# First attention of an eight-core Flamingo block: one weight load on another queue, and a new order of its steps

### Which function is being tuned?

```python
x = x + tanh(g_xattn[0]) * _L0_xattn_ref(_layernorm(x), ctx_512, Wq, Wk, Wv, Wo, bo)
...
def _L0_xattn_ref(q, kv, Wq, Wk, Wv, Wo, bo):
    qh = (q @ Wq).reshape(B, N, 16, 64).transpose(0, 2, 1, 3)
    kh = (kv @ Wk).reshape(B, M, 16, 64).transpose(0, 2, 1, 3)
    vh = (kv @ Wv).reshape(B, M, 16, 64).transpose(0, 2, 1, 3)
    attn = softmax(einsum('bhnd,bhmd->bhnm', qh, kh) * 64 ** -0.5)
    out = einsum('bhnm,bhmd->bhnd', attn, vh).transpose(0, 2, 1, 3).reshape(B, N, 1024)
    return out @ Wo + bo
```

### What was edited?

The first half of the query weights is now loaded by SyncE's queue, as its third transfer: behind the tokens and the weights of the keys, ahead of the weights of the values. ScalarE's queue keeps the second half. All numbers of `FIRST_PLAN` are new. As sorted, TensorE's order at the start changes from

`turn_tokens, keys 0, keys 1, project 0, values 0, project 1, project 2, mask and scores 0, values 1, project 3, scores 1, transpose_probs 0`

to

`keys 0, turn_tokens, keys 1, project 0, project 1, mask and scores 0, project 2, values 0, values 1, scores 1, transpose_probs 0, project 3`.

On ScalarE the copy of keys 0 comes ahead of the copy of the tokens, the copy of keys 1 moves behind three copies of queries, and the tanh of the gates moves forward to the second group's probabilities. On VectorE the copy of the odd keys 1 moves ahead of the first minimum, and the bias moves forward. No instruction is added or taken away, the dummy products included.

```diff
--- before.py
+++ after.py
@@ -114,29 +114,29 @@
 
 FIRST_PLAN = {
 
-    "turn_tokens": (4750,),
-    "project_keys": (6300, 7156),
-    "project_values": (9614, 11509),
-    "project": (8400, 10228, 11081, 12000, 13091, 13538, 14672, 15935),
-    "mask": (11294, 12620, 13304, 14457, 14927, 16148, 17379, 18610),
-    "scores": (11295, 12621, 13305, 14458, 14928, 16149, 17380, 18611),
-    "transpose_probs": (12835, 14244, 15186, 16363, 17594, 18825, 19776, 21073),
-    "weigh_values": (13816, 15400, 16631, 17862, 19093, 20324, 21556, 22787),
-    "transpose_heads": (15828, 17273, 18290, 19521, 20966, 22154, 23215, 24018),
-    "output": (17059, 18397, 20752, 21287, 22261, 23322, 24125, 24713),
-    "copy_input": (5123,),
-    "copy_keys": (7433, 8289),
-    "copy_values": (11187, 12725),
-    "copy_qk": (9934, 11679, 11871, 13216, 14126, 15036, 16122, 17836),
-    "exponent": (12221, 13666, 14298, 15384, 16466, 17204, 18395, 19626),
-    "copy_probs": (13388, 14758, 15844, 16926, 18116, 19347, 20256, 21554),
-    "copy_heads": (16294, 17664, 18855, 20534, 21832, 22527, 23588, 24391),
-    "gates": (19026,),
-    "copy_odd_keys": (7433, 12096),
-    "minimum": (11871, 13197, 13881, 15034, 15504, 16725, 17956, 19187),
-    "invert_sums": (14511, 16095, 17326, 18557, 19788, 21019, 22251, 23482),
-    "divide_heads": (14724, 16308, 17539, 18770, 20001, 21232, 22464, 23695),
-    "bias": (23893,),
+    "turn_tokens": (8256,),
+    "project_keys": (7400, 8363),
+    "project_values": (11200, 11614),
+    "project": (9600, 10014, 10869, 13577, 14005, 15202, 16530, 17761),
+    "mask": (10654, 12466, 13790, 14987, 15574, 16850, 17981, 19205),
+    "scores": (10655, 12467, 13791, 14988, 15575, 16851, 17982, 19206),
+    "transpose_probs": (13321, 14774, 15888, 17065, 18324, 19548, 20544, 21668),
+    "weigh_values": (14346, 16102, 17333, 18564, 19795, 21026, 22258, 23489),
+    "transpose_heads": (16744, 18196, 19420, 20223, 21882, 22900, 23917, 24720),
+    "output": (18992, 20330, 21454, 22686, 23219, 24024, 24827, 25415),
+    "copy_input": (8863,),
+    "copy_keys": (8533, 11617),
+    "copy_values": (12573, 13427),
+    "copy_qk": (10334, 10548, 11445, 14656, 14828, 15778, 17064, 18295),
+    "exponent": (11947, 14196, 15000, 16160, 17407, 18466, 19376, 20328),
+    "copy_probs": (13918, 15460, 16620, 17867, 19098, 20049, 21025, 22149),
+    "copy_heads": (17235, 18926, 19836, 21303, 22427, 23273, 24290, 25093),
+    "gates": (15950,),
+    "copy_odd_keys": (8533, 9496),
+    "minimum": (11231, 13683, 14367, 15564, 16151, 17427, 18769, 19782),
+    "invert_sums": (15041, 16797, 18028, 19259, 20490, 21721, 22953, 24184),
+    "divide_heads": (15254, 17010, 18241, 19472, 20703, 21934, 23166, 24397),
+    "bias": (18439,),
 }
 SECOND_PLAN = {
 
@@ -402,6 +402,7 @@
 
             load(resid[:], t["x"], loaded["x"])
             load(wkv_a[0:CD, 0:INNER], t["wkv_a"][:, 0:INNER], loaded["ctx"])
+            load(wqo_a[:, 0, 0:HALF], t["wqo_a"][:, 0:HALF], loaded["wq_a"])
             load(wkv_a[0:CD, INNER:2 * INNER], t["wkv_a"][:, INNER:2 * INNER], loaded["wv_a"])
             load(wqo_a[:, 1, :], t["wqo_a"][:, INNER:2 * INNER], loaded["wo_a"])
             load(row[:], t["row"].partition_broadcast(P), loaded["row"])
@@ -948,7 +949,6 @@
 
             load(const[:, 0:P], t["const"][:, 0:P], loaded["ident"])
             load(ctx_t[0:CD, :], t["ctx_t"], loaded["ctx"])
-            load(wqo_a[:, 0, 0:HALF], t["wqo_a"][:, 0:HALF], loaded["wq_a"])
             load(wqo_a[:, 0, HALF:INNER], t["wqo_a"][:, HALF:INNER], loaded["wq_b"])
             attention(0)
             landed(act, "const")
```

### What does the profiler show before the change?

How to read it: one execution, slowest core, us unless ns; L and a number is a source line. 1 busy time by engine, 2 the same in 40 slices (tenths; PEclk the granted TensorE clock), 3 DMA queues, 4 the chain that set the end, 5 groups by cost and what they waited for, 6 DMA issues and landing times.

```text
span 242.5 us, 5320 instructions; the slowest of 8 cores (240.6 to 242.5 us)
## 1 busy us (share of the span) xinstructions
PE 232.3 (96%) x1522; PEld 184.6 (76%) x1522; DVE 151.7 (63%) x518; ACT 160.1 (66%) x543; POOL 95.4 (39%) x118
## 2 busy tenths in 40 slices
PE   8699989999999999999999999999999998999996
PEld 2488556888569885898668995798758984959995
DVE  5145379754997459953797549964599543535342
ACT  2187359964999559975799659995699763832210
POOL 4036059600897019900596008930299000000000
DMA  6999999999306000430007000060000000000000
GB/s 116 224 292 298 323 339 324 333 335 325 145 25 252 3 1 1 129 133 3 3 0 259 3 0 3 25 237 3 0 4 0 3 0 3 1 1 3 0 3 11
DMA packets 5999, 25.25 MB, mean 104 GB/s; under 512 B 828, under 2 KB 2172, under 8 KB 5330
## 3 DMA queue, kind: packets, MB, share of 16 engines
q1 hardware_dynamic: 5458, 24.29, 30.7%
q10 hardware_dynamic: 512, 0.61, 1.4%
HBM read 24.83 MB, written 0.07 MB: 103 GB/s over the span
## 4 chain that ended last, share of the span: by engine, by line
PE 55%; issue 22%; DVE 9%; POOL 8%; DMA 4%; ACT 1%; ACTq 0%; DVEq 0%; POOLq 0%
PE ps L587 8%; PE ps L627 7%; PE ps L761 6%; POOL rnorm L986 4%; DMA wqo_a<-in_wqo_a 4%; PE ps L604 4%; PE ps L556 4%; PE ps L530 4%; PE ps L661 4%; PE ps L771 3%; PE ps L479 3%; POOL rot_cos L979 2%; DVE rot_sin L1098 2%; PE ps L640 2%; PE ps L724 2%
## 5 line engine op out<-in xcount | busy, mean ns | idle before, releaser
L986 POOL TENSOR_TENSOR rnorm<-sumsq,minus_half 128x4 f32<-128x4 f32 x48 | 51.1, 1067 | 32.6 <-DVE sumsq L1105 32.4
L882 ACT ACTIVATE probs<-ps,row_min 128x128 f32<-128x128 f32 (+1 forms) x128 | 37.8, 362 | 1.6 <-DVE row_min L1133 1.3
L1133 DVE TENSOR_REDUCE row_min<-ps 128x2 f32<-128x256 f32 (+1 forms) x64 | 25.0, 392 | 17.0 <-PE ps L587 15.4
L971 POOL TENSOR_TENSOR rstd<-moments,minus_half 128x1 f32<-128x1 f32 x10 | 5.6, 556 | 76.1 <-DVE moments L1175 48.9
L587 PE MATMUL ps<-keys_t,queries_t 128*128 128x256 f32 x96 | 31.0, 404 | 0.0
L979 POOL TENSOR_TENSOR rot_cos<-rot_cos,rot_sin 128x256 f32<-128x256 f32 x42 | 30.3, 728 | 0.0
L530 PE MATMUL ps<-wqkv,x_shift_t 128*128 128x256 f32 x96 | 27.2, 386 | 0.2 <-DVE half_gate L1072 0.2
L872 ACT ACTIVATE keys_t<-ps 64x128 f32<-64x128 f32 x96 | 25.8, 269 | 0.6
L890 ACT ACTIVATE probs_t<-ps 128x256 f32<-128x256 f32 (+1 forms) x64 | 23.3, 383 | 3.8 <-PE ps L604 2.5
L627 PE MATMUL ps<-values,probs_t 128*128 128x65 f32 x192 | 25.8, 267 | 0.0
L627 PEld LDWEIGHTS ps<-values,probs_t 128*128 128x128 f32 x192 | 25.2, 191 | 0.7
(11 more groups left out here) (169 smaller groups left out, 451.4 us busy)
## 6 DMA issues: line engine op xcount, KB each, us to landing
wqkv<-in_wqkv SPq DMA_DIRECT2D x5, 1536.0 KB, 26.2
wqkv<-in_experts SPq DMA_DIRECT2D x8, 768.0 KB, 6.3
wo_w<-in_wo_w SPq DMA_DIRECT2D x6, 853.0 KB, 18.7
wqkv<-in_wqkv SPq DMA_DIRECT2D x2, 512.0 KB, 12.1
w_full<-in_w_full SPq DMA_DIRECT2D x6, 128.0 KB, 25.7
row<-in_row SPq DMA_DIRECT2D x1, 578.0 KB, 12.0
wkv_a<-in_wkv_a SPq DMA_DIRECT2D x2, 256.0 KB, 5.4
wqo_a<-in_wqo_a ACTq DMA_DIRECT2D x2, 256.0 KB, 10.6
```

Of the source, the lines that this page charges most:

```text
L882: act.activation(probs[:, n % 2, h, 0:keys], found, ACT.Exp, bias=row_min[:, n % 2, h:h + 1], scale=-1.0).then_inc(p_sb, 1)
L986: pool.tensor_tensor(rnorm[:, m % 2], sumsq[:, m % 2], minus_half[:], ALU.pow).then_inc(rn_sb, 1)
L1133: dve.tensor_reduce(row_min[:, n % 2], found, AX.X, ALU.min).then_inc(mn_sb, 1)
```

### How fast was the old version?

| | |
|---|---|
| median of 3 runs | 245.55 us (245.29 to 246.57) |
| profiled execution, its own time | 244.42 us |
| its span on the slowest core (core 3) | 242.5 us (cores: 240.6 to 242.5) |
| TensorE busy | 232.3 us, 96% of the span |
| ScalarE, VectorE, GpSimd busy | 160.1, 151.7, 95.4 us |
| chain of waits up to the first query product | DMA of the query weights, 1.75 to 11.64 us |
| last output product of the first attention | 27.69 us |
| first product of the first local layer | 31.15 us |

### Faster or slower?

Run time went up by 0.76%.

The changed kernel takes 246.66 us (median of 16 runs, 244.99 to 247.25 without one disturbed run); the kernel before, run beside it, 244.83 us. The ratio is 1.0076, with a 95% interval of 1.0048 to 1.0105: the change costs about 0.8%.

What follows compares the result with a forecast made beforehand. The start was bound by TensorE's wait for the query weights (11.64 us); queries near 10.4, less 0.15 given back, saved 1.05 us. Weighed about equally with no gain from a late clock, some 0.4 saved: 245.1 us, between 243.9 and 246.8.

Steps and rivals of the forecast that it cites:

- the start of a core with its clock up: TensorE's start: keys 0 from about 6.3 us, then transpose, eight dummies, keys 1, one dummy; queries near 10.4, 1.2 us earlier.
- The landing of the context: Before keys 0: the context lands at 1.2 + 5.1 = about 6.3 us, and keys 0 can begin.
- nothing changes behind the first query product: Behind the queries' start: the same products follow; 0.15 us given back for the copy of keys 1 (0.42 us) on ScalarE.
- I weigh the two about equally: TensorE's start: 1.05 us saved or no gain, about equally likely; likeliest sum some 0.4 us saved.
- clock up in time: TensorE's start: dummies at the higher clock, queries begin near 10.4 us, 1.05 us saved; weighed about equally with the other case.
- clock up late: TensorE's start: rise 3 us later, keys and some dummies at half speed, queries near 12 us; weighed about equally.
- no gain: The saving claimed if the clock rises 3 us later and the queries begin near 12 us.
- The prediction's own worst case: TensorE's start: clock rises near 11 us, keys 0 takes 1.9, six dummies 0.43 each, queries at 12.8; kernel 246.8 us.

### Why was the prediction wrong?

The forecast was a small gain, 245.1 us; the change costs 0.76%, 246.66 us, beside 244.83 for the kernel before.

**The main cause.** TensorE now does the first group of keys ahead of the transpose of the tokens, and that step carries eight dummy products. On each core TensorE is through with its nine start dummies at 5.2 us, waits for the context until 5.5 to 7.9 us, and then has the keys, the transpose, eight dummies and the second keys ahead of its first query product. On five of the eight cores of the profile after it does part of them with the clock down. With this swap alone, made to the kernel before, the time rose by 0.62%; with the swap alone taken out of the changed kernel the loss was gone (ratio 0.9989). The median core became 2.1 us slower (242.9 for 240.8 us). About half of that went when five more dummies filled the idle stretch and no clock fell (241.8), and the other half when the eight dummies behind the tokens were left out as well (240.8, for 240.6 of the kernel before beside it).

**Right: the start of a core with its clock up.** The prediction had the query weights land near 8 to 9 us on the other queue, and added the keys, the transpose, eight dummies, the second keys and a dummy behind the landing of the context: 4.1 us. The weights landed at 8.6 us on the slowest core. Core 3 took 3.85 us (6.77 to 10.62), and it had no wait for the query weights left. The landing of the context was taken from one core, near 6.3 us; over the eight cores of the profile after it lay at 5.5 to 7.9.

**Right: nothing changes behind the first query product.** The prediction gave back 0.15 us for the copy of the second keys in ScalarE's busy stretch. From the first query product to the first local layer, core 3 took 19.51 us before (11.64 to 31.15) and 19.43 after (10.62 to 30.05); nothing was given back.

**Wrong: "I weigh the two about equally".** This is the step that failed. The two cases, clock up in time (queries at 10.4 us) and clock up late (queries near 12), were averaged as if the kernel had one core. It has eight, and the slowest sets the time. In the profile after, three of eight cores had the clock up all through the start (queries at 10.50 to 10.74 us), four began the keys at half speed (1.99 us for 1.12; queries at 11.52 to 11.93), and one lost a clock that it had (13.45). That one core makes the 244.3 us. In 13 of 15 executions the slowest core recorded no such fall and still had a span of 243.1 to 245.2 us. With the swap alone, one such core was traced: context at 7.04 us, clock up at about 13.5, queries at 14.11, span 245.0. The chance that all eight keep the clock is small, and the slow case had to be the forecast. The late case was also priced too low: "no gain", though queries at 12 us are 0.4 us later than the 11.64 of before.

The prediction's own worst case had the right mechanism, a clock that rises only near 11 us with the keys and six dummies at half speed; core 4 had its keys in 1.99 us and six to seven of its dummies slow. That its 246.8 us lie 0.1 us from the measured time is in part luck: it stood on 245.55 us for the kernel before, which took 244.83 beside the change, so it meant a loss of 1.3 us where 1.8 was measured.

**Missed: a clock that has risen can fall again.** The prediction only asked when the clock first rises. On core 7 it had risen before 8 us, and 2.7 us without work ahead of that were followed by a granted clock of 0.50 from about 9.1 to 12.5 us. Eight dummies took 3.50 us for 1.89. This form is the rarer one in the changed kernel: the slowest core had a mean clock below 0.996 in 2 of 15 executions. That the clock counts, early or late, is shown by adding work: five more dummies at the start of the changed kernel, which shorten the idle stretch, made it about 1% faster (0.9977 for 1.0076 of the kernel before), and no core of 80 showed a low clock. How much the eight dummies add as mere work is not settled for the slowest core. Leaving them out of the changed kernel gave 1.0043 (1.0001 to 1.0086), but in four of those ten executions the slowest core was one of a pair of neighbours with a low mean clock, and in the one trace with such a pair that clock was lost at the end of the span (0.81 from 222 us on), not at the start; the other six have a median of 244.94 us, for 245.26 of the kernel before.

The Trainium skill, "TensorE: Matmul & The Clock Gate", Part 1, puts it so: "the default state is throttled, and activity releases the throttle", and says that the moment of the rise differs from run to run. The trace agrees that it differs: under one program, in one execution, four cores ran the first keys at the upper and four at the lower level.

**Missed: the moved transfer makes another one late.** The prediction took the query weights out of the way and put nothing in their place. The weights of the values, now one place further back in the queue, landed at 12.4 us on the slowest core with the transfer moved alone (issued at 2.35, 10.01 us under way), and TensorE stood idle for 3.3 us until then; that kernel was 0.61% slower than before. In the changed kernel the late start hides it: no core waits for these weights. With the token step put back ahead of the keys, the queries began at 9.03 to 9.56 us on all cores and the ratio was still 0.9989; five cores then waited for the values' weights, the slowest of them longest (1.76 us). The Trainium skill, "DMA: Bandwidth & Descriptors", "Issuing engines are not separate DMA queues", says that transfers issued from different engines share the same 16 DMA engines. The traces agree as far as they go: the DMA share of core 3 was 0.86 to 1.09 in each stretch of two microseconds from 2 to 12 us before, and 0.74 to 1.09 after, which leaves little room for a transfer to come earlier without another coming later.

**Missed: which core sets the time before.** The one profile before showed a slowest core that waited for the query weights (2.05 us). Five of its eight cores began their queries at 9.21 to 9.78 us, with 0.92 us of waiting at most, and had little to gain from earlier weights. Over 25 executions of that kernel, the slowest core had a low mean clock in 18. None of these has a trace, so where the clock fell in them is not known.

### What carries over to other kernels?

Dummy products that keep TensorE's clock up belong where TensorE would stand idle, ahead of a wait; a step that carries them must not be moved behind the wait, and the order of the real work is not all that a plan moves. When a chance event per core (a clock, a late transfer) enters a sum and the slowest of eight cores is the metric, forecast the bad case, not the mean. When a load is moved up, ask which one moves down and what waits for that next. And before a small ratio is put down to the part that was changed, look where in the span the slowest cores lost their time.

### What did the runs show of the hardware that was not expected?

- The granted clock fell to 0.50 in an idle stretch of TensorE, or when TensorE was at work again behind it. In the changed kernel TensorE was idle for 2.71 us up to 7.91 us, and the clock fell at about 9.1 us. With the moved transfer alone it was idle for 3.29 us up to 12.49, and the clock fell at about 11.4 (0.61 on average from 11 to 13 us). With the token step put back ahead of the keys it was idle for 1.76 us up to 12.73, and the clock fell at about 12.6 (0.79 on average from 12 to 13 us). A fall did not always follow: core 3 of the kernel with five more dummies at the start stood idle for 1.92 us and kept the clock, and so did core 2 with the moved transfer alone behind 2.09 us.
- A pause as short as 0.29 us behind 4 us of dummies (core 4 after) went with a clock that came up only near 10 us; with no pause, on cores 3, 5 and 7 of the kernel before, dummies issued from 5.2 us reached the upper level within about 1.3 us (eight took 2.43 to 2.56 us, for 1.89 at the upper level). That the pause is the cause is not shown: three cores after paused for 1.45 to 1.68 us and ran the keys behind it at the upper level.
- The granted clock reads 1.00 ahead of the first rise, where products of 512 columns take 0.43 us; only their length tells the level. So a core with a mean of 1.00 can have had a slow start (span 245.0 us with the swap alone).
- A pair of neighbouring cores can run the last 20 us at a granted clock of 0.81 with TensorE busy throughout: cores 0 and 1 of the kernel without the later dummies, from 222 us on. It adds some 4 us to such a core, an estimate from 0.19 of 20 us.
- With one program on eight cores, the context of 19 KB landed at 5.5 to 7.9 us.
